# Mixture of experts: features split from PSUM, the router behind the first chunk, routing spread over the units, the last norm inside the last unit

### Which function is being tuned?

```python
def _moe(x, w_router, wg, wu, wd):
    xf = x.reshape(-1, E)
    logits = xf @ w_router
    probs = jax.nn.softmax(logits, axis=-1)
    topw, topi = jax.lax.top_k(probs, TOP_K)
    topw = topw / jnp.sum(topw, axis=-1, keepdims=True)
    combine = jnp.sum(jax.nn.one_hot(topi, NUM_EXPERTS) * topw[..., None], axis=1)
    g = jax.nn.silu(jnp.einsum('td,xdh->txh', xf, wg))
    u = jnp.einsum('td,xdh->txh', xf, wu)
    eo = jnp.einsum('txh,xhd->txd', g * u, wd)
    return jnp.einsum('txd,tx->td', eo, combine)
h = x + _attention(_rmsnorm(x, g1), wq, wk, wv, wo)
y = h + _moe(_rmsnorm(h, g2), w_router, wg, wu, wd)
x = _layernorm(x + y, axis=-1)
```

### Which lines change?

The features XT are also split in the tail of the attention: ScalarE writes the high part XH straight out of PSUM, VectorE the low part XL out of PSUM, before XT itself is written. Eight extra bf16 matmuls that no one reads run between the last projection and the transposes, and one ScalarE instruction that uses Silu stands there. The attention and the experts are one block instead of two. The router's matmuls stand behind the first chunk of unit 0. VectorE's routing work is cut into four pieces between operations of units 0 and 1, the exponential stands in unit 0 behind the third Silu, and turning and copying the routing weights moves into unit 2. The residual sum on GpSimd moves to units 8 and 9, the scaling of units 0 to 2 to units 3 and 4. At the end the sum of the first 14 units and the last two units are turned separately and added by VectorE; the first half's turn stands inside the last down product, and the last norm is written out in the experts' own stage, interwoven with unit 15.

The diff, cut to its core (the removed lines of VectorE's routing are those that the four new functions hold):

```diff
+            if parts is not None:
+                act.activation(ch["pad"][:, 0, 0:1], ch["unround"][:, :], ACT.Silu).then_inc(silu_ready, 1)
+                for half in range(2):
+                    act.wait_ge(x_turned, half + 1)
+                    act.activation(parts[0][:, cols(half)], psum[:, 4 + half, :], ACT.Copy, scale=par[:, gain:gain + 1])\
+                        .then_inc(x_high, 1)
             if featT is not None:
                 for half in range(2):
+                    if parts is not None:
+                        act.wait_ge(x_low, half + 1)
...
+            if parts is not None:
+                for half in range(2):
+                    dve.wait_ge(x_high, half + 1)
+                    dve.scalar_tensor_tensor(out=parts[1][:, cols(half)], in0=psum[:, 4 + half, :], scalar=par[:, gain:gain + 1],
+                                             in1=parts[0][:, cols(half)].bitcast(F32), op0=ALU.mult, op1=ALU.subtract)\
+                        .then_inc(x_low, 1)
...
+            for _n in range(warm):
+                pe.matmul(psum[:, 7, :], ch["identb"][:, :], ch["causal"][:, :].unsqueeze(1).to_broadcast([P, 8, S]),
+                          start=True, stop=True)
...
+            rows = out.rearrange("(t b) s d -> (b s) t d", b=2)
+            for half in range(2):
+                sp.wait_ge(normed, TH * (half + 1))
+                sp.dma_start(rows[:, half * TH:(half + 1) * TH, :], ch["X"][:, half * TH:(half + 1) * TH, :]).then_inc(stored, 16)
+            sp.wait_ge(stored, 32)
...
-            for half in range(2):
-                tiles = slice(half * TH, (half + 1) * TH)
-                pool.tensor_tensor(rest[:, tiles, :], rest[:, tiles, :], add[:, tiles, :], ALU.add).then_inc(rest_done, 1)
             split(2)
             for u in range(2, UNITS - 2):
                 if u % 2 and u + 3 < UNITS:
                     split((u + 3) // 2)
                 gather(u)
-            pool.wait_ge(summed, UNITS - 4)
+                if u in (8, 9):
+                    tiles = slice((u - 8) * TH, (u - 7) * TH)
+                    pool.tensor_tensor(rest[:, tiles, :], rest[:, tiles, :], add[:, tiles, :], ALU.add).then_inc(rest_done, 1)
+            for half in range(2):
+                tiles = slice(half * TH, (half + 1) * TH)
+                pool.wait_ge(var_done, half + 1)
+                pool.tensor_tensor(rstd[:, tiles], var[:, tiles], ch["minus_half"][:, tiles], ALU.pow).then_inc(root_done, 1)
...
-                    pe.wait_ge(x_low, half + 1)
+                    half_ready(pe, low_ready, half)
...
+                    if u == 0 and c == 0:
+                        route()
+                    if u == 2 and c == 1:
+                        turn_routing()
+
+            def turn_routing():
+                pe.wait_ge(comb_done, 1)
+                pe.transpose(psum[0:NT * NE, 7, 0:P], comb[:, :, :].rearrange("p e t -> p (e t)"), ch["identf"][:, :])\
+                    .then_inc(comb_turned, 1)
+
+            def route():
+                for t in range(NT):
+                    if t % TH == 0:
+                        half_ready(pe, feat, t // TH)
+                    mm = pe.matmul(psum[:, 7, t * NE:(t + 1) * NE], XT[:, tile_cols(t)], ch["wrout"][:, :], start=True,
+                                   stop=True)
+                mm.then_inc(logits_done, 1)
...
                 for c in range(HC):
+                    if u == UNITS - 1 and c == 1:
+                        turn_last(0)
...
-            for t in range(NT):
-                mm = pe.matmul(psum[:, 7, t * NE:(t + 1) * NE], XT[:, tile_cols(t)], ch["wrout"][:, :], start=True,
-                               stop=True)
-            mm.then_inc(logits_done, 1)
+            def turn_sum():
+                for half in range(2):
+                    pe.wait_ge(summed, UNITS - 5 + half)
+                    pe.wait_ge(silu_done, HC * UNITS - 2 + half)
+                    for i in range(TH):
+                        mm = pe.transpose(psum[:, half, i * P:(i + 1) * P], acc[:, tile_cols(half * TH + i)], ch["identf"][:, :])
+                    mm.then_inc(acc_turned, 1)
+
+            def turn_last(half):
+                pe.wait_ge(scaled, UNITS - 1 + half)
+                pe.wait_ge(added, half + 1)
+                for i in range(TH):
+                    mm = pe.transpose(psum[:, half, i * P:(i + 1) * P], part[:, half, i * P:(i + 1) * P], ch["identf"][:, :])
+                mm.then_inc(turned, 1)
+
             up(0)
             up(1)
             down(0)
-            pe.wait_ge(comb_done, 1)
-            pe.transpose(psum[0:NT * NE, 7, 0:P], comb[:, :, :].rearrange("p e t -> p (e t)"), ch["identf"][:, :])\
-                .then_inc(comb_turned, 1)
             for u in range(2, UNITS):
                 up(u)
                 if u == 2:
                     pe.wait_ge(comb_kept, 1)
                 down(u - 1)
-            def turn_sum(half):
-                pe.wait_ge(summed, UNITS - 5 + half)
-                for i in range(TH):
-                    mm = pe.matmul(psum[:, half, i * P:(i + 1) * P], acc[:, tile_cols(half * TH + i)], ch["identf"][:, :],
-                                   start=(i == 0), stop=True, skip_group_check=True)
-                mm.then_inc(acc_turned, 1)
-
-            def turn_last(half):
-                pe.wait_ge(scaled, UNITS - 1 + half)
-                pe.wait_ge(acc_turned, half + 1)
-                for i in range(TH):
-                    mm = pe.matmul(psum[:, half, i * P:(i + 1) * P], part[:, half, i * P:(i + 1) * P], ch["identf"][:, :],
-                                   start=False, stop=True, skip_group_check=True)
-                mm.then_inc(turned, 1)
-
-            pe.wait_ge(silu_done, HC * UNITS)
-            turn_sum(0)
-            turn_last(0)
-            turn_sum(1)
+            turn_sum()
             down(UNITS - 1)
             turn_last(1)
...
-            for half in range(2):
-                act.activation(XH[:, cols(half)], XT[:, cols(half)], ACT.Copy).then_inc(x_high, 1)
-            act.wait_ge(chain, 2)
-            act.activation(prob[:, :, :], prob[:, :, :], ACT.Exp).then_inc(exp_done, 1)
+            def exponentials():
+                act.wait_ge(chain, 2)
+                act.activation(prob[:, :, :], prob[:, :, :], ACT.Exp).then_inc(exp_done, 1)
+
             def keep_routing():
                 act.wait_ge(comb_turned, 1)
                 act.activation(comb_rows[0:NT * NE, :], psum[0:NT * NE, 7, 0:P], ACT.Copy).then_inc(comb_kept, 1)
@@ -1956,10 +1996,12 @@
                 silu(u, 0)
                 silu(u, 1)
                 high(u, 0)
-                if u == 1:
+                silu(u, 2)
+                if u == 0:
+                    exponentials()
+                high(u, 1)
+                if u == 2:
                     keep_routing()
-                silu(u, 2)
-                high(u, 1)
                 high(u, 2)
...
-            def unit(u):
-                multiply(u, 0)
-                multiply(u, 1)
-                low(u, 0)
-                multiply(u, 2)
-                low(u, 1)
-                low(u, 2)
-
-            for half in range(2):
-                dve.wait_ge(x_high, half + 1)
-                dve.tensor_tensor(XL[:, cols(half)], XT[:, cols(half)], XH[:, cols(half)].bitcast(F32), ALU.subtract)\
-                    .then_inc(x_low, 1)
             n = 0
...
+            def shifted_logits():
+                dve.wait_ge(logits_done, 1)
+                logits = psum[:, 7, 0:NT * NE].rearrange("p (t e) -> p t e", e=NE)
+                own(dve.tensor_reduce(hi[:, :], logits, AX, ALU.max))
+                own(dve.tensor_tensor(prob[:, :, :], logits, wide(hi[:, :]), ALU.subtract))
+
+            def two_largest():
+                dve.wait_ge(exp_done, 1)
+                own(dve.tensor_reduce(total[:, :], prob[:, :, :], AX, ALU.add))
+                own(dve.reciprocal(total[:, :], total[:, :]))
+                own(dve.tensor_tensor(prob[:, :, :], prob[:, :, :], wide(total[:, :]), ALU.mult))
+                own(*[dve.max(top[:, t, :], prob[:, t, :]) for t in range(NT)])
+                own(*[dve.max_index(at[:, t, :], top[:, t, :], prob[:, t, :]) for t in range(NT)])
+
+            def share():
+                own(dve.tensor_copy(atf[:, :, :], at[:, :, :]),
+                    dve.tensor_tensor(total[:, :], top[:, :, 0], top[:, :, 1], ALU.add))
+                own(dve.reciprocal(total[:, :], total[:, :]),
+                    *[dve.tensor_tensor(pick[:, k, :, :], wide(atf[:, :, k]),
+                                        iota[:, :].unsqueeze(1).to_broadcast([P, NT, NE]), ALU.is_equal) for k in range(2)])
+
+            def combine():
+                own(*[dve.tensor_tensor(pick[:, k, :, :], pick[:, k, :, :], wide(top[:, :, k]), ALU.mult) for k in range(2)])
+                own(dve.tensor_tensor(pick[:, 0, :, :], pick[:, 0, :, :], pick[:, 1, :, :], ALU.add))
```

(98 more changed lines are left out.)

### What did one profiled run look like?

How to read it: one execution, slowest core, us unless ns; L and a number is a source line. 1 busy time by engine, 2 the same in 40 slices (tenths; PEclk the granted TensorE clock), 3 DMA queues, 4 the chain that set the end, 5 groups by cost and what they waited for, 6 DMA issues and landing times. The chain is left out here.

```text
span 488.1 us, 10731 instructions
## 1 busy us (share of the span) xinstructions
PE 416.2 (85%) x4186; PEld 287.2 (59%) x4186; DVE 345.9 (71%) x752; ACT 287.9 (59%) x502; POOL 185.6 (38%) x150
## 2 busy tenths in 40 slices
PE   2999789988947677989997879789969999999991
PEld 1466325565634554777776546535648788888880
DVE  3487598667977973557446579798877977777764
ACT  1787586638837654776765468417745566666630
POOL 5652285444313602273411363244312034444411
PEclk9999999999987787999999999999996999999996
DMA  3641000000000001200000000000003222221101
GB/s 110 186 122 25 0 0 3 0 2 1 3 2 0 0 1 31 48 3 19 23 8 3 2 2 1 1 1 1 3 1 99 89 93 91 93 92 43 44 1 43
DMA packets 23372, 15.73 MB, mean 32 GB/s; under 512 B 9541, under 2 KB 22042, under 8 KB 23322
## 3 DMA queue, kind: packets, MB, share of 16 engines
q1 hardware_dynamic: 22488, 14.69, 10.1%
q10 hardware_dynamic: 834, 0.37, 0.3%
HBM read 14.49 MB, written 0.56 MB: 31 GB/s over the span
## 5 line engine op out<-in xcount | busy, mean ns | idle before, releaser
L364 POOL TENSOR_TENSOR Kx<-KT,head_of 128x1024 f32<-128x1024 f32 x32 | 60.8, 1910 | 48.7 <-PE psum L744 32.4
L630 DVE TENSOR_REDUCE mx<-psum 128x16 f32<-128x1024 f32 x32 | 39.1, 1222 | 21.9 <-PE psum L744 21.5
L1971 DVE TENSOR_TENSOR psum<-psum,sg 128x512 f32<-128x512 f32 x48 | 33.4, 700 | 22.2 <-PE psum L1386 14.3
L1931 ACT ACTIVATE sg<-psum 128x512 f32<-128x512 f32 x48 | 28.6, 596 | 23.7 <-PE psum L1386 23.7
L554 ACT ACTIVATE Pr<-Pr 128x1024 f32<-128x1024 f32 x32 | 33.8, 1057 | 9.5 <-DVE Pr L639 7.7
L1384 PE MATMUL psum<-XH,WH 128*128 128x512 f32 x96 | 39.0, 407 | 0.4 <-DVE PL L1975 0.4
L1386 PE MATMUL psum<-XH,WL 128*128 128x512 f32 x96 | 38.6, 402 | 0.0
L1385 PE MATMUL psum<-XL,WH 128*128 128x512 f32 x96 | 38.6, 402 | 0.0
L766 PE MATMUL psum<-identf,Pr 128*128 128x128 f32 x256 | 34.5, 277 | 4.7 <-ACT Pr L554 4.4
L568 ACT ACTIVATE PT<-psum 128x512 f32<-128x512 f32 x64 | 34.7, 594 | 5.3 <-PE psum L766 3.9
L744 PE MATMUL psum<-Kx,QT 64*64 64x512 f32 x256 | 34.4, 613 | 0.7 <-ACT QT L346 0.7
(11 more groups left out here) (325 smaller groups left out, 1057.7 us busy)
## 6 DMA issues: line engine op xcount, KB each, us to landing
weight<-routing_rows SPq DMA_DIRECT2D x8, 512.0 KB, 4.6
We<-in_L_ffn_wg_dram SPq DMA_DIRECT2D x8, 192.0 KB, 2.4
We<-in_L_ffn_wu_dram SPq DMA_DIRECT2D x8, 192.0 KB, 2.5
We<-in_L_ffn_wd_dram SPq DMA_DIRECT2D x8, 192.0 KB, 3.9
QKr<-in_L_attn_w_qkv_dram SPq DMA_DIRECT2D x32, 32.0 KB, 1.8
ffw<-in_L_attn_ff_w_dram SPq DMA_DIRECT2D x2, 256.0 KB, 3.2
C<-in_ctx_dram SPq DMA_DIRECT2D x1, 512.0 KB, 4.5
bw<-in_L_ffn_w_dram SPq DMA_DIRECT2D x2, 256.0 KB, 3.8
```

What stands on the lines that cost most here:

```text
L364: return pool.tensor_tensor(ch["Kx"][:, t % 2, :, :], ch["KT"][:, tile_cols(t)].unsqueeze(1).to_broadcast([P, 8, P]), ch["head_of"][:, :]. ...
L630: dve.tensor_reduce(mx[:, s, :], scores_of(s), AX, ALU.max).then_inc(max_done, 1)
L1971: dve.tensor_tensor(psum[:, HC + c, :], psum[:, HC + c, :], sg[:, c, :], ALU.mult).then_inc(prod_done, 1)
```

### How fast was the old version?

| what | before |
|---|---|
| time, median of 3 runs | 491.69 us (490.36 to 493.54) |
| the profiled execution: its time, its span | 489.92 us, 488.1 us |
| mean granted TensorE clock, share of full speed | 0.946 |
| TensorE matmuls busy | 416.2 us (85%) |
| VectorE, ScalarE, GpSimd busy | 345.9 us (71%), 287.9 us (59%), 185.6 us (38%) |
| expert products of TensorE, lines 1384 to 1386 | 432 in all, 24.1%, 23.8% and 23.8% of the chain that ended last, from 355 us on |
| VectorE, multiply gate and lift, line 1971 | 48 times, 700 ns each |
| VectorE, low part of the hidden product, line 1975 | 48 times, 685 ns each |
| ScalarE, Silu, line 1931, and high part, line 1937 | 48 times each, 596 and 595 ns |

### What did the forecast say?

TensorE was taken to set the pace in the experts, but VectorE in the front. From 491.7 us, 0.8 (front), 1.1 (tail) and 0.9 (gaps perhaps counted too long) came off, giving 488.9 us, range 485.6 to 491.8.

### What happened to the run time?

The edit saved 1.1% of the run time.

The changed kernel took 484.75 us (median of 4 runs, 483.97 to 485.59) against 491.02 us for the kernel before in the same comparison. The ratio is 0.9894, with a 95% interval of 0.9856 to 0.9932. Timed a second time in 9 runs it took 486.9 us against 489.88 us, ratio 0.9916 (0.988 to 0.9952). So it is faster by 0.8 to 1.1%.

The account below looks back on a forecast made before the run.

Parts of the forecast that it names:

- The start: Start of the experts: earlier first product, router at full clock and clock held by eight extra products gain some 4.6 us.
- The give-back: Units 0 to 2: table loads and late routing make TensorE wait, so about 4 us are given back.
- VectorE, not TensorE, sets it: First units of the experts: VectorE's order of work sets the front's time, so the front keeps only 0.8 us.
- The front as a whole: Start and first units together: 4.6 us gained, about 4 us given back, 0.8 us kept.
- The end: Tail: first half's sum and statistics run beneath the last down product, so the second half's pow starts about 1.1 us sooner.
- The total: Whole kernel: 491.7 less 0.8, 1.1 and 0.9 us gives 488.9 us, range 485.6 to 491.8.
- a margin for waits counted too long: Whole kernel: 0.9 us taken off the forecast time for gaps that may have been counted too long.
- the likely outcome: Whole kernel: time within 1% of the kernel before, chance 0.71.
- the less likely one: Whole kernel: faster by over 1% than the kernel before, chance 0.23.

### Why the prediction came near, and where it was wrong

The main cause of the measured outcome is the new end of the kernel: half of its gain is that 16 turns of float32 tiles became transposes (1.8 us), the other half the order in which the last sums and the norm stand (1.8 us). The new front gained nothing. Put alone on the kernel before it gave a ratio of 0.9898 and 121.71 us from the attention's last pow to the end; the whole change gave 121.76, the kernel before 125.46. With the old end put back the changed kernel took as long as the kernel before (489.75 against 490.13 us; 125.62 from the pow).

**The start, forecast to gain 4.6 us.** The forecast was that the first product would no longer wait for the router and the second split, that the extra bf16 products would hold the clock, and that the router would take half its time. All three came, and the gain was 4.45 (first product) + 2.0 (clock) - 1.7 (router, now behind it) = 4.7 us. The first product went from 7.10 to 2.65 us behind the pow. The router, now behind it, holds TensorE for 1.71 us (estimated 1.8). The clock stayed at 1.00, and the 2.0 us that the first products had lost came back. Without the eight products the clock went to 0.50, its level of 1.2 GHz, for the first 12 us of the experts, and the kernel was 4.65 us longer. The Trainium skill's page "TensorE: Matmul & The Clock Gate" (What's actually happening) says that the throttled clock is the default and that activity releases it; these two runs agree.

**The give-back, forecast as 4 us on VectorE.** Right in its sum by luck, and partly wrong in its reason. The waits of TensorE, from one start to the next, came to 4.6 us against 0.6 before, where the forecast had 4.9 against 0.9. Up to the down product of unit 1 they were 2.9 us, 2.0 less than forecast (0.83 us in unit 1 for 1.1, 0.70 in unit 2 for 1.8, 1.36 ahead of the down product of unit 1 for 2). The other 1.7 us stand where nothing was forecast: the down product of unit 2 waits for the first scaling, which VectorE does behind the third multiply of unit 3. Taking the routing away, with the weights asked for 20 us before that product, left the wait as it was. The step "VectorE, not TensorE, sets it" failed as it was put: if VectorE's chain set the front, slower work on TensorE would have been hidden beneath it, and of the 5.5 us that the lower clock cost without the eight extra products only 0.8 us were; with the router's matmuls put ahead of the first product again each wait kept its size. TensorE's own time and these waits add up. ScalarE's change of table is 1.28 us each time, at 370.29 between a Silu that ended at 370.27 and the Exp at 371.58. The Trainium skill's page "ScalarE: Activation LUTs" (What ACT_TABLE_LOAD costs) gives 1283 ns for the load, as measured here, and a drain of about 1380 ns on top, which this trace does not have.

**The front as a whole, forecast 0.8 us gained.** This step failed. Already by its own terms, 4.6 less 4, it is 0.6 us. Measured it is 4.7 - 4.0 = 0.7 us by the same terms, but a term was left out: the first product behind a gap takes 0.31 to 0.34 us to the next instead of 0.23, and the changed kernel has six more such restarts, 0.6 us. From the pow to the first turn of the sum the kernel before took 108.57 us and the changed one 108.43, and with the front of the kernel before and the new end it was 108.40: no gain. The times say the same, with the old end put back the ratio was 1.0007 (0.9973 to 1.0041).

**The end, forecast 1.1 us gained.** This is the step that failed most, in size: from the first turn of the sum to the end of the span it went from 16.89 to 13.33 us, 3.56 us, and 3.86 us when the old end was put back behind the new front. The forecast looked only at what stands behind the last scaling, and only at the statistics that no longer queue. Two terms were left out or too small. First, the 16 turns (12 ahead of the last down product and 4 behind it before, 8 ahead, 4 within and 4 behind it after) changed from float32 matmuls against the identity matrix, two instructions for each tile, to transposes, one for each: with the matmuls put back and the order kept, the kernel lost 1.81 us. This stood in the diff and in the profile's counts (x8 for four turns), on TensorE, the engine that bounds the stretch. The Trainium skill's page "Perfetto Trace Analysis" (Transposes) says to use transpose and not a standard matmul for a logical transpose; the trace agrees. Second, the order brought 1.8 us where 1.1 were forecast: with the matmuls kept and the order new, the way from the last down product to the end of the last apply was 1.4 us shorter than before (6.41 against 7.79 us), and the way from the first turn to the end of that product 0.4 us (4.97 against 5.33).

**The total, forecast 488.9 us from 491.7, measured 484.75 and then 486.9.** Forecast 2.8 us, of which 0.9 was a margin for waits counted too long. Shown by the runs as the change's own: 3.7 us. That the two are near is luck: the front's 0.8 us and the margin's 0.9 us did not come (the waits were 4.6 us where 4.9 were counted), and an end short by 2.5 us made up for them. The first time lies 0.85 us under the stated range of 485.6 to 491.8, but it stands against 491.02 us and not 491.7; its ratio on 491.7 gives 486.5, and the second time is 486.9. The two gains, 1.1% and 0.8%, lie on either side of the 1% between the likely outcome (0.71) and the less likely one (0.23), and either interval takes in both. The remaining 2.6 us of the first comparison's 6.3 belong to no part of the change that the runs show: the pow stood at 362.64 and 361.44 in the two first profiles, 1.2 us apart, and at 366.05 in the second profile of the very same changed kernel.

### What carries over to other kernels?

Before costing a rearrangement, count the instructions in each group on the bounding engine, before and after: an identity matmul in float32 was two instructions and a transpose one, which was half of this gain. An engine made idle ahead of a bound stretch costs twice, the gap itself and the clock behind it, and eight unused products in the gap saved 4.65 us here. Work dealt out over the units of a pipeline leaves a wait at each seam where the next engine needs its result at once; look for the consumer of each piece (here the down product of unit 2 behind scale(0)), as these waits add to the bounding engine's time and undid a start that was 4.5 us sooner. Count the restarts too: each of these waits cost 0.1 us more in the first product behind it.

### What did the runs show of the hardware that was not expected?

The clock of the same code differs from one execution to the next. Between the pow at about 275 us and the one at about 309 to 312 us, in an attention that is the same in all kernels, the profiles took 33.9 us, 35.4 us or 38.2 us. The granted clock in the window 280 to 300 us was 1.00 in the kernel before, 0.91 in the changed kernel and 0.83 in the one with the router first, in that order of times:

```profile
280.00:300.00 20.00, 17.08 (x239) 1.00 0.01 2
```

```profile
280.00:300.00 20.00, 17.14 (x263) 0.91 0.01 2
```

```profile
280.00:300.00 20.00, 17.16 (x188) 0.83 0.00 1
```

The second profile of the changed kernel has 38.2 us there and the first 35.4, so it is not the change; what decides it stays open. That spread is as large as the gain, so the parts of such a gain have to be sized from a shared event inside the profile, and the times can only confirm them.
